# Attention's other queues written out step by step, with loads and store ahead of the spills

### What is the reference?

```python
def _L0_attn_ref(x, wq, wk, wv, wo, bo):          # x: 32 x 256 x 128, 16 heads of 8
    q, k, v = (split_heads(x @ w.T) for w in (wq, wk, wv))
    attn = q @ k.T / sqrt(8)
    attn = attn + slopes[h] * -abs(key - query)
    attn = softmax(attn)
    return merge_heads(attn @ v) @ wo.T + bo

def _L0_ffn_ref(x, ...):                          # hidden size 512, ternary weights with row scales
    h = silu(x @ w1.T * s1) * (x @ w2.T * s2)
    h = gelu(h @ h1.T * t1)
    h = gelu(h @ h2.T * t2)
    return h @ w3.T * s3

x = layernorm(x + _L0_attn_ref(x, ...))
x = layernorm(x + _L0_ffn_ref(x, ...))
```

### What was edited?

The sync queue's step now issues the second maxima, the load of xT, the store of x1 and the load of x ahead of the spills. The transposed input is loaded once, into a ring of six buffers from which both projections read, and the second load (xv) is gone. The last slots of queries and keys are spilled by one transfer, so there are five spills in place of six. All loops of attention are written out, all waits are against constants, and the extra counter increments are gone. The network keeps its loops. The order of TensorE's, ScalarE's, VectorE's and GpSimd's own work is the same.

```diff
-SPILLS = (("q", slice(0, 3), (0, 1, 2)), ("q", slice(3, 5), (0, 1)), ("q", slice(5, 6), (0,)),
-          ("k", slice(0, 3), 0), ("k", slice(3, 5), 1), ("k", slice(5, 6), 2))
+SPILLS = 5
+XT_BUFS = 6
...
-        xT_sb = [sb(f"xT_sb{i}", [P, SEQ]) for i in range(2)]
-        xv_sb = [sb(f"xv_sb{i}", [P, SEQ]) for i in range(2)]
+        xT_sb = [sb(f"xT_sb{i}", [P, SEQ]) for i in range(XT_BUFS)]
...
-        STEPS = dict(first=-4, loop_from=4, loop_to=BATCH - 8, last=BATCH + 1, unroll=4)
-        FIRST = STEPS["first"]
+        FIRST, LAST = -4, BATCH + 1
...
-                for side, slots, part in SPILLS:
-                    n = "qk".index(side)
-                    dst = qk_dram[par, n].rearrange("r d h t -> (d h) r t")[:, slots, :]
-                    if isinstance(part, tuple):
-                        src = qk_sb[par][:, 0:len(part), n, :]
-                    else:
-                        src = qk_sb[par][:, part, n, :].unsqueeze(1).broadcast_to([P, slots.stop - slots.start, SEQ])
-                    sp.dma_start(dst, src).then_inc(spilled, DMA)
+                parts, terms = qk_sb[par], qk_dram[par].rearrange("n r d h t -> n (d h) r t")
+                for first, last in ((0, 3), (3, 5)):
+                    sp.dma_start(terms[0, :, first:last, :], parts[:, 0:last - first, 0, :]).then_inc(spilled, DMA)
+                for first, last, r in ((0, 3, 0), (3, 5, 1)):
+                    sp.dma_start(terms[1, :, first:last, :],
+                                 parts[:, r, 1, :].unsqueeze(1).broadcast_to([P, last - first, SEQ])).then_inc(spilled, DMA)
+                sp.dma_start(terms[:, :, 5, :].rearrange("n p t -> p n t"),
+                             parts.rearrange("p r n t -> p (r n) t")[:, 0:6:5, :]).then_inc(spilled, DMA)
 
...
@@ -339,46 +336,42 @@
                 par = s % 2
                 if live(t, BATCH):
                     max_rows(t, s, 1)
+                if live(t + 5, BATCH):
+                    wait(sp, v_done, t)
+                    wait(sp, xT_landed, (t + 5) * DMA)
+                    sp.dma_start(xT_sb[(t + 5) % XT_BUFS][:], xT[t + 5]).then_inc(xT_landed, DMA)
+                if live(t - 3, BATCH):
+                    wait(sp, x1_done, t - 2)
+                    wait(sp, x1_stored, (t - 3) * DMA)
+                    sp.dma_start(x1_dram[t - 3], x1_sb[1 - par][:]).then_inc(x1_stored, DMA)
+                if live(t, BATCH):
+                    wait(sp, xb_done, t - 1)
+                    wait(sp, x_landed, t * DMA)
+                    sp.dma_start(x_sb[par][:], x[t].rearrange("(a p) d -> p a d", p=P)).then_inc(x_landed, DMA)
                 if live(t + 3, BATCH):
-                    wait_apart(sp, qk_split, t + 4, passed["sp"])
-                    wait_apart(sp, stacked, (t + 3) * GROUPS * DMA, passed["sp"])
+                    wait(sp, qk_split, t + 4)
+                    wait(sp, stacked, (t + 3) * GROUPS * DMA)
                     spill(1 - par)
-                if live(t - 3, BATCH):
-                    wait_apart(sp, x1_done, t - 2, passed["sp"])
-                    wait_apart(sp, x1_stored, (t - 3) * DMA, passed["sp"])
-                    sp.dma_start(x1_dram[t - 3], x1_sb[1 - par][:]).then_inc(x1_stored, DMA)
-                if live(t + 5, BATCH):
-                    wait_apart(sp, qk_done, t + 4, passed["sp"])
-                    wait_apart(sp, xT_landed, (t + 5) * DMA, passed["sp"])
-                    sp.dma_start(xT_sb[1 - par][:], xT[t + 5]).then_inc(xT_landed, DMA)
-                if live(t + 1, BATCH):
-                    wait_apart(sp, v_done, t, passed["sp"])
-                    wait_apart(sp, xv_landed, (t + 1) * DMA, passed["sp"])
-                    sp.dma_start(xv_sb[1 - par][:], xT[t + 1]).then_inc(xv_landed, DMA)
-                if live(t, BATCH):
-                    wait_apart(sp, xb_done, t - 1, passed["sp"])
-                    wait_apart(sp, x_landed, t * DMA, passed["sp"])
-                    sp.dma_start(x_sb[par][:], x[t].rearrange("(a p) d -> p a d", p=P)).then_inc(x_landed, DMA)
                 if live(t + 1, BATCH):
                     max_rows(t + 1, (s + 1) % STACKS, 0)
                 if live(t + 3, BATCH):
-                    wait_apart(sp, spilled, (t + 4) * len(SPILLS) * DMA, passed["sp"])
-                    if live(t - 1, BATCH):
-                        wait_apart(sp, scores_b, t * HEADS, passed["sp"])
-                    if isinstance(t, int) and t + 3 < STACKS:
+                    wait(sp, spilled, (t + 4) * SPILLS * DMA)
+                    wait(sp, scores_b, t * HEADS)
+                    if t + 3 < STACKS:
                         sp.wait_ge(rows_laid[t + 3], 2)
                     stack((s + 3) % STACKS, 1 - par)
...
-            drive(sp, step, **STEPS)
+            for t in range(FIRST, LAST + 1):
+                step(t, t % STACKS)
...
-            def project_v(t, par):
+            def project_v(t):
                 if live(t + 3, BATCH):
                     wait(pe, qk_copied, t + 4)
                 elif live(t - 2, BATCH):
                     wait(pe, oT_copied, t - 1)
-                wait(pe, xv_landed, (t + 1) * DMA)
+                wait(pe, xT_landed, (t + 1) * DMA)
                 for tb in range(BLK):
-                    mm = pe.matmul(ps_m[:, SEQ + tb * D:SEQ + (tb + 1) * D], xv_sb[par][:, tb * P:(tb + 1) * P],
+                    mm = pe.matmul(ps_m[:, SEQ + tb * D:SEQ + (tb + 1) * D], xT_sb[t % XT_BUFS][:, tb * P:(tb + 1) * P],
                                    wv_sb[:], start=True, stop=True, skip_group_check=True)
                 mm.then_inc(v_done, 1)
...
-                    mm = pe.matmul(ps_m[:, n * SEQ:(n + 1) * SEQ], w[:], xT_sb[par][:], start=True, stop=True,
+                    mm = pe.matmul(ps_m[:, n * SEQ:(n + 1) * SEQ], w[:], xT_sb[(t + 4) % XT_BUFS][:], start=True, stop=True,
...
-            drive(act, step, **STEPS)
+            for t in range(FIRST, LAST + 1):
+                step(t, t % STACKS)
...
-                        wait_apart(dve, scores_a, b_a * HEADS + h_a + 1, passed["dve"])
+                        wait(dve, scores_a, b_a * HEADS + h_a + 1)
...
-            drive(dve, step, **STEPS)
+            for t in range(FIRST, LAST + 1):
+                step(t, t % STACKS)
...
-            drive(pool, step, **STEPS)
+            for t in range(FIRST, LAST + 1):
+                step(t, t % STACKS)
```

More of the change, by code:

```diff
@@ L175, in __init__, with norm_x1 @@
         self.x1_done, self.x1_stored = sem("x1_done"), sem("x1_stored")
-def norm_x1(nc, pool, b, par, carried, passed):
+def norm_x1(nc, pool, b, par, carried):
     mv = carried.meanvar[par]
     vareps, rstd = carried.vareps, carried.rstd
-    wait_apart(pool, carried.stats_done, (b + 1) * BLK, passed)
+    wait(pool, carried.stats_done, (b + 1) * BLK)
     nc.gpsimd.tensor_scalar(vareps[:], mv[:, :, 1], EPS, None, ALU.add).then_inc(carried.eps_done, 1)
@@ L186, in norm_x1 @@
     wait(pool, carried.rstd_done, b + 1)
-    wait_apart(pool, carried.x1_stored, (b - 1) * DMA, passed)
+    wait(pool, carried.x1_stored, (b - 1) * DMA)
     for a in range(BLK):
@@ L252, in attention @@
         ps_m = ctx.enter_context(nc.psum_tensor("ps_m", [P, 512], F32))
-        passed = {e: sem(f"passed_{e}") for e in ("sp", "dve", "pool")}
         qk_const_landed = sem("qk_const_landed")
@@ L261, in attention @@
         v_laid = sem("v_laid")
-        xT_landed, xv_landed, x_landed = sem("xT_landed"), sem("xv_landed"), sem("x_landed")
+        xT_landed, x_landed = sem("xT_landed"), sem("x_landed")
         qk_done, qk_copied, qk_first, qk_left = sem("qk_done"), sem("qk_copied"), sem("qk_first"), sem("qk_left")
@@ L328, in max_rows @@
             def max_rows(b, i, hf):
-                wait_apart(sp, m_split, b * 2 + hf + 1, passed["sp"])
+                wait(sp, m_split, b * 2 + hf + 1)
                 for r in range(MPARTS):
@@ L364, in step @@
                 if live(t + 3, BATCH):
-                    wait_apart(sp, spilled, (t + 4) * len(SPILLS) * DMA, passed["sp"])
-                    if live(t - 1, BATCH):
-                        wait_apart(sp, scores_b, t * HEADS, passed["sp"])
-                    if isinstance(t, int) and t + 3 < STACKS:
+                    wait(sp, spilled, (t + 4) * SPILLS * DMA)
+                    wait(sp, scores_b, t * HEADS)
+                    if t + 3 < STACKS:
                         sp.wait_ge(rows_laid[t + 3], 2)
                     stack((s + 3) % STACKS, 1 - par)
-                if isinstance(t, int) and t == BATCH - 1:
+                if t == BATCH - 1:
                     for i in range(4):
@@ L376, in step @@
                     load_chunk(sp, x1_dram, 0, carried.x_in, carried.xin_landed)
-                if isinstance(t, int) and t == BATCH:
+                if t == BATCH:
                     sp.wait_ge(carried.xT_done, 1)
                     load_chunk(sp, x1_dram, 1, carried.x_in, carried.xin_landed)
-            drive(sp, step, **STEPS)
```

(51 more changed lines are left out.)

### What does the profiler show before the change?

One profiled execution on the slowest core, in us unless ns is written; L12 is line 12 of the kernel. 1 busy time (PEld: TensorE's weight loads), 2 busy tenths in 40 slices (PEclk: granted clock), 3 DMA queues, 4 the chain that ended last, 5 costly groups with the idle time before them and its releaser, 6 DMA issues. The chain is left out here.

```text
span 951.8 us, 24670 instructions
## 1 busy us (share of the span) xinstructions
PE 832.9 (88%) x8322; PEld 595.5 (63%) x8322; DVE 638.4 (67%) x1300; ACT 615.8 (65%) x1093; POOL 316.9 (33%) x491
## 2 busy tenths in 40 slices
PE   1688988798888889888899896899999999999995
PEld 0455655555555555555556554688888888888883
DVE  3567766577677667577677762657667777777664
ACT  4066666566566656566567573677777777777773
POOL 7345455354354454355456462000100000000101
PEclk9999999899899999899899997999999999999998
DMA  4765655445545555555556411101111111111001
GB/s 126 169 131 135 133 137 121 124 117 125 129 119 128 131 124 124 120 126 137 124 141 147 113 54 36 39 23 34 33 33 33 41 38 43 33 44 33 23 23 45
DMA packets 107061, 85.35 MB, mean 90 GB/s; under 512 B 12832, under 2 KB 100000, under 8 KB 106976
## 3 DMA queue, kind: packets, MB, share of 16 engines
q1 hardware_dynamic: 106096, 81.25, 34.8%
q0 software_dynamic: 880, 2.88, 1.1%
HBM read 50.01 MB, written 33.55 MB: 88 GB/s over the span
## 5 line engine op out<-in xcount | busy, mean ns | idle before, releaser
L668 DVE TENSOR_REDUCE negmax<-ps_a 128x2 f32<-128x512 f32 x512 | 323.9, 684 | 145.2 <-PE ps_a L417 143.9
L597 ACT ACTIVATE probs<-ps_b 128x512 f32<-128x512 f32 x512 | 269.8, 605 | 87.1 <-PE ps_b L417 85.3
L402 PE MATMUL ps_a<-qk_stack 52*128 52x256 bf16 x1024 | 194.1, 282 | 83.3 <-issue 28.9
L410 PE MATMUL ps_b<-qk_stack 54*128 54x256 bf16 x1024 | 190.6, 278 | 1.9 <-ACT probs L597 1.9
L402 PEld LDWEIGHTS ps_a<-qk_stack 52*128 52x128 bf16 x1024 | 69.2, 96 | 141.3 <-issue 70.1
L460 PE MATMUL ps_o<-probs,v_aug 128*32 128x256 f32 x2048 | 143.7, 396 | 3.6 <-issue 3.6
L417 PE MATMUL ps_a<-corner_sb,eye_sb 64*128 64x128 bf16 x1024 | 144.5, 223 | 0.0
L417 PE MATMUL ps_b<-corner_sb,eye_sb 64*128 64x128 bf16 x1024 | 141.6, 219 | 0.0
L932 ACT ACTIVATE gelu_f<-ps_r,sc 128x512 f32<-128x512 f32 x128 | 88.4, 691 | 79.6 <-PE ps_r L873 72.1
L1030 POOL TENSOR_SCALAR vareps_f<-meanvar_f 128x4 f32<-128x4 f32 x16 | 9.9, 621 | 333.4 <-DVE meanvar_f L1016 333.4
L417 PEld LDWEIGHTS ps_a<-corner_sb,eye_sb 64*128 64x128 bf16 x1024 | 100.1, 99 | 10.1
(11 more groups left out here) (101 smaller groups left out, 1476.2 us busy)
## 6 DMA issues: line engine op xcount, KB each, us to landing
qk_stack<-qk_scratch SPq DMA_DIRECT2D x64, 384.0 KB, 5.8
qk_scratch<-qk_sb SPq DMA_DIRECT2D x64, 192.0 KB, 2.2
qk_scratch<-qk_sb SPq DMA_DIRECT2D x64, 128.0 KB, 2.1
xT_sb<-in_xT SPq DMA_DIRECT2D x32, 128.0 KB, 2.2
qk_scratch<-qk_sb SPq DMA_DIRECT2D x64, 64.0 KB, 1.8
xv_sb<-in_xT SPq DMA_DIRECT2D x32, 128.0 KB, 2.3
qk_stack<-mrow SPq DMA_DIRECT2D x256, 2.0 KB
x_sb<-in_x SPq DMA_DIRECT2D x32, 128.0 KB, 2.3
```

Of the source, the lines that this page charges most:

```text
L402: pe.matmul(ps_a[a_bank(k)][:, qb * SEQ:(qb + 1) * SEQ], q_stack[i][rows_of, j, qb * P:(qb + 1) * P], k_stack[i][rows_of, j, :], start=(qb ...
L410: pe.matmul(ps_b[B_BANK[k]][:, kb * SEQ:(kb + 1) * SEQ], k_stack[i][rows_of, j, kb * P:(kb + 1) * P], q_stack[i][rows_of, j, :], start=(kb ...
L597: nc.scalar.activation(probs[:, h % HALF, :], ps_b[B_BANK[k]][:], ACT.Exp, scale=slope[h]).then_inc(exp_done, 1)
L668: nc.vector.tensor_reduce(negmax[:, h_a // HALF, h_a % GROUPS, h_a % HALF // GROUPS, :], ps_a[a_bank(k)][:].rearrange("p (b k) -> p b k", ...
```

### What were the times without the change?

| what | before |
|---|---|
| time, median of 3 runs (lowest to highest) | 948.8 us (948.06 to 949.98) |
| the profiled execution's own time, and its span | 953.6 us, 951.8 us |
| PE, DVE, ACT, POOL busy in the span | 88%, 67%, 65%, 33% |
| PE busy in 160 to 455 us of the span | 252.2 us of 295 us |
| granted clock of TensorE, 160 to 455 us and 456 to 500 us | 0.95, 0.95 |
| attention's end and the network's start | about 560 to 600 us |
| DMA share, 160 to 455 us | 0.52, at 124 GB/s |
| spills to landing (192, 128 and 64 KB) | 2.2, 2.1, 1.8 us |
| a stack (two of 384 KB) to landing | 5.8 us each |

### Did it help?

The edit saved 6.2% of the run time.

The change makes the kernel faster: 889.0 us, median of 4 runs (886.74 to 891.35), against 948.4 us beside it; the ratio is 0.938, 95% interval 0.934 to 0.943. That is outside the range of 900 to 926 us, on the fast side.

The account below looks back on a forecast made before the run. A step was taken to last as long as TensorE's stream with its stalls. 35 us from 20 looped steps and about 3 us from 12 others made a 38 us gain, for 911 us, range 900 to 926.

Parts of the forecast that it names:

- The first maxima as the stall: Attention, TensorE at head 0: 1.94 us idle until late maxima rows land; reordering sends those rows about 3.7 us earlier.
- the mark: Attention's looped steps: 17.3 us each, to fall to about 15.5 us, judged by written-out steps 15.2 us apart.
- the 12 others: Attention's steps outside the 20 looped ones: to gain about 3 us from the same earlier maxima rows.
- 20 x 1.75: Attention's 20 looped steps: the saving from earlier maxima rows and writing out, 35 us in all.
- The clock: TensorE in attention: granted clock, 0.9 to 1.0, may fall by 0.02 with a denser stream, costing 10 us over 500 us.
- Writing out: Attention's loops: removes register waits and counter updates; overlaps with the new order, as TensorE's 21.3 us of stalls are loop excess.
- The prediction's way to the other side: Attention, four engines: instruction fetch stalls 20 steps by 2.1 us each, 42 us against 38 us, for 953 us; slower: 0.03.

### Why was the prediction right in its direction and wrong in its size?

**Main cause.** Attention before was set by a chain on the sync queue that closed on itself in every step. In the step at 283 us: the stack was issued at 283.29, and the spills waited for it to land until 289.93; then came six spills (3.9 us), the store and three loads (3.1 us), the four maxima transfers (2.7 us and a gap), and at 299.89 the next stack. The sync queue's timeline of the kernel before, from the store to the next stack:

```profile
294.22 0.36 SPq L349 DMA_DIRECT2D x_scratch<-x_sb  x1
294.98 0.34 SPq L353 DMA_DIRECT2D xT_sb<-in_xT  x1
295.71 0.34 SPq L357 DMA_DIRECT2D xv_sb<-in_xT  x1
296.30 0.38 SPq L361 DMA_DIRECT2D x_sb<-in_x  x1
...
299.89 0.82 SPq L326 DMA_DIRECT2D qk_stack<-qk_scratch  x2
```

From 283.29 to 299.89 us are 16.6 us, with a mean of 17.2 us over the loops, where TensorE's stream, with its short waits for VectorE, takes 14.6 us when no transfer is late (every middle step after the change, with TensorE busy for 293.5 of 306.5 us). Over the stretch from 150 to 430 us the sync queue waited for a stack 16 times, once a step, 38.9 us in all. The test that moves nothing shows it best: with the spills only waiting for the stack that was read from their own half of the scratch, the looped kernel fell from 944.5 to 907.6 us (ratio 0.961, 0.956 to 0.965). Putting the store and loads into the stack's flight alone gave 902.4 us, writing all out alone 917.5 us, and the whole change, which also drops one load and one spill, 889.0 us. After the change all middle steps are 14.6 us long, and from 150 to 480 us the sync queue waits for no stack.

**The first maxima as the stall.** The prediction named TensorE's idle time at head 0, ahead of late maxima rows. The place was right: in three stalls TensorE resumes 1.1 to 1.2 us after the last of the four issues ends (249.30 and 250.45, 299.61 and 300.75, 316.45 and 317.60). But it is a symptom. With the maxima issued ahead of the store and loads, in the loops, the kernel took 944.6 us (ratio 0.999, 0.997 to 1.002), and TensorE stalled on the second load of the transposed input (xv), 20.8 us over 13 steps.

**Which steps could serve as the mark.** This is the step that failed. The prediction took the written-out steps of the kernel before, 15.2 us, as where looped steps would go (15.5 us), and gave the 12 others 3 us. These steps were themselves held by the same chain. The sync queue's waits of the kernel before from 458 to 566 us, behind its loop, and with all steps written out in the old order, from 150 to 460 us:

```profile
SPq L85 <- DMA qk_stack<-qk_scratch: 13.7, 5, 3.4
```

```profile
SPq L85 <- DMA qk_stack<-qk_scratch: 61.7, 20, 3.8
```

In the second kernel the stacks were 15.7 us apart. So the mark lay above what the steps could reach, 14.6 us. The copies of V from the first looped step to the one behind the last, before and after:

```profile
L606 ACT ACTIVATE v_aug<-ps_m x21: 385/385/386, 113.8 to 458.5; 128x256 f32<-128x256 f32 x21
```

```profile
L599 ACT ACTIVATE v_aug<-ps_m x21: 384/384/384, 107.9 to 399.8; 128x256 f32<-128x256 f32 x21
```

The 20 looped steps fell from 344.7 to 291.9 us, 52.8 us where the prediction had 35 (20 x 1.75), and the rest of attention's steps gave 8.6 us where it had 3. Two slips in its text weigh little: from 17.3 to 15.5 us are 1.8 us, for which the sum has 1.75, and the change moves two loads ahead of the spills, not three.

**The clock.** The prediction had the granted clock only as a loss, of 10 us in a denser stream. It went the other way. Busy time, granted clock and DMA of 18 looped steps before, then of 21 steps after:

```profile
core 0: us, PE busy (x) PEld busy (x) DVE busy (x) ACT busy (x) POOL busy (x), PEclk, DMA share, GB/s
...
147.30:458.50 311.20, 266.25 (x3820) 173.81 (x3817) 212.28 (x415) 193.37 (x396) 147.11 (x236) 0.95 0.53 125
```

```profile
122.50:429.00 306.50, 293.52 (x4456) 194.36 (x4452) 244.45 (x483) 221.41 (x463) 169.63 (x273) 1.00 0.59 138
```

Per step TensorE's idle time fell from (311.2 - 266.25) / 18 = 2.50 us to (306.5 - 293.52) / 21 = 0.62 us, and its busy time from 14.79 to 13.98 us, at a clock of 0.95 and 1.00. So 1.9 us of the 2.7 us a step are idle time and 0.8 us go with the clock, about 16 us of the 20 looped steps' gain (an estimate, 20 x 0.8). The low clock came behind stalls: six stalls of TensorE of 2.0 to 3.5 us, ahead of head 0, are followed at once by products of 0.37 us and more. A seventh, of 2.36 us at 128.40, is followed by products of 0.27 us at first, and the clock from 128 to 134 us is 0.72; behind two of 1.94 and 1.95 us (300.75 and 420.73) it stays at 1.00. One of the six follows, in TensorE's timeline of the kernel before and in stretches around it (busy of PE, PEld, DVE, ACT, POOL, then granted clock, DMA):

```profile
246.47 0.28 PE L402 MATMUL ps_a<-qk_stack 52*128 52x256 bf16 x1
...
250.45 0.37 PE L402 MATMUL ps_a<-qk_stack 52*128 52x256 bf16 x1 [3.48 <-issue]
```

```profile
231.00:248.00 17.00, 15.20 (x229) 9.59 (x221) 12.46 (x24) 11.55 (x25) 8.90 (x16) 1.00 0.53 126
...
252.00:256.00 4.00, 4.00 (x32) 2.62 (x28) 2.09 (x6) 1.56 (x3) 0.00 (x0) 0.51 0.83 128
256.00:260.00 4.00, 3.77 (x61) 2.34 (x59) 3.25 (x9) 2.56 (x6) 0.00 (x0) 1.00 0.52 156
```

The bf16 products of 0.27 to 0.28 us take 0.37 us and more behind the idle 3.48 us, and the clock is 0.51, its lower level of 1.2 GHz, from 252 to 256 us, and back at 1.00 (2.4 GHz) from 256 us. The Trainium skill, "TensorE: Matmul & The Clock Gate", section "Part 1: The HAM clock gate", puts it so: "the default state is throttled, and activity releases the throttle." By that rule fewer stalls mean a higher clock, and the traces agree: 0.95 became 1.00.

**Writing out.** The prediction saw that it overlaps with the order. It does: 0.955 for the order and 0.971 for writing out would multiply to 0.927, and the whole change, with one load and one spill fewer on top, gave no more than 0.938. This fits a chain that gives nothing more once it is shorter than TensorE's 14.6 us: with the spills put back ahead of the loads in the kernel after, it took 890.1 us against 889.0, and the intervals of the two ratios overlap. Writing out acts on the chain through closer issues: 0.49 us from one load to the next in place of 0.6 to 0.8 us, and in the steps shown 8.4 us from the first spill to the next stack (302.83 to 311.22) in place of 10.0 us (289.93 to 299.89). The prediction's way to the other side, stalls of 2.1 us a step to fetch written-out instructions, did not come; no step of the middle is longer than 14.6 us.

**What stays open.** With the new order alone, the looped kernel takes 902.4 us, 13 us more than the kernel after, which is written out and also has the ring, one load fewer and five spills. With the sync queue written out too it took 896.2 us, with VectorE in its place 900.8 us. The remaining 7 us were traced neither to the other loops nor to these transfers. Nor are the transfers' own shares known: with all loops written out and the old order, the ring, the dropped load and the merged spill together took the kernel from 917.5 to 890.1 us, and none of them was run by itself. What holds the looped kernel at 15.4 us from stack to stack once its spills no longer wait for the latest stack is open as well.

### What carries over to other kernels?

When a queue issues transfers in order and waits for landings, follow one of its own issues to the same issue a step later, and add up landing, issue times and gaps: if the sum is the step time and every turn holds a wait for a transfer, that queue is likely the bound, however busy TensorE looks. Then fill the wait with transfers whose conditions are already met, or narrow the wait to the transfer that really has to be over; moving a late transfer ahead of others inside the same chain gave nothing here (944.6 us against 944.5). Don't take a faster stretch of the same kernel as the floor before it is known what bounds that stretch.

### What did the runs show of the hardware?

- What a transfer costs the sync queue in issue does not follow its size: in the kernel before, from 150 to 430 us, a stack of 384 KB took 0.39 us, a load of 128 KB 0.35 to 0.39 us, a spill of 64 to 192 KB 0.49 us, and one of the 2 KB maxima 0.64 us (medians). Twenty transfers a step kept the queue at work for 16.6 - 2.9 = 13.7 us of the step at 283 us; the DMA engines' share over the looped steps was 0.53, which does not show it.
- A wait ahead of a transfer holds everything behind it in that queue. Nothing was issued from 287.01 to 289.93 us, though the store and the loads behind the wait had what they needed: with them ahead of the spills, the store went out 0.4 us after the maxima (308.44 and 308.87). The Trainium skill, "DMA: Bandwidth & Descriptors", section "Anatomy of one DMA — SWDGE (gpsimd) path", says, in its account of transfers that GpSimd issues, that a semaphore wait takes place on the issuing sequencer before dispatch. The sync queue's rows show the same.
- An idle 3.48 us of TensorE was followed by the granted clock's lower level until 256 us, and an idle 1.94 us (at 300.75 us) by products at full speed (0.27 us) and a clock of 1.00.
